# Moving two tiles' first rows forward, packing the router's products into fewer PSUM banks, and splitting the last store

## The chip, the cores and the metric

One core of a Trainium2 chip runs the kernel. The time is device microseconds of one execution; lower is better. The runs of the kernel before took 67.53, 67.71 and 67.74 us, median 67.71.

## The reference

x has 8 sequences of 128 tokens with 512 features, 1024 tokens in all. Two layers are added to x one after the other.

```
# layer 0: a base product and a gated low-rank one
base   = x @ W.T                                   # 512 x 512
logits = x @ Wr.T + 5 * one_hot(language_ids)      # 8 experts
topw, topi = top_k(logits, 2); gates = softmax(topw) spread over the 8 experts
h      = einsum('btd,erd->bter', x, A)             # 8 experts x rank 16 = 128
x      = x + base + 2 * einsum('bter,bte,eor->bto', h, gates, B)
# layer 1: weights corrected by eight int32 matrices
W1 = weight + einsum('i,ijk->jk', scale * wscale, wq) + dot(scale, len)
b1 = bias   + einsum('i,ij->j',   scale * bscale, bq) + dot(scale, len)
x  = x + x @ W1.T + b1
```

## The kernel before

The host transposes x, so that features lie on the 128 partitions: four rows k (128 features each) of two halves (512 tokens each). The identity of each residual is added into the weights. Every large product is done in split precision: an operand is rounded to `hi`, the rest is `lo`, and a product is three matmuls of 128x512, hi x hi, hi x lo and lo x hi (`mm3`, lines 509 to 512; `by_products`, 552 to 571, does the same with the three kinds in groups of four). ScalarE rounds (`split_x` 279, `split_y` 295, `split_w1` 300), VectorE subtracts (`x_low` 365, `w0_low`, `y_low` 442, `w1_low`), and each tells TensorE by a semaphore that counts.

Layer 0 has four output tiles m in each half, each summed over rows k in one PSUM bank: `L0_BANK` gives banks 0 to 3 for half 0 and 4, 5, 6, 0 for half 1. TensorE first runs six warm-up matmuls into bank 7, then row 0 of the router and low-rank product ("experts", `expert` at 528) for the first four token tiles, then rows 0, 1 and 2 of half 0 (`by_products`), then the experts of all eight token tiles in plain fp32 (136 columns, two matmul records for each call), then row 3 of half 0. The eight expert tiles use banks 4 to 7 in turn (`H_BANK`, 105), so half 1 of layer 0, in banks 4 to 6, starts only behind them. ScalarE copies each expert tile out (`evacuate`, 287), and TensorE waits for these copies where a bank is used again.

When all eight are out, VectorE routes (`route`, 407): bias, top 2, gates, and the gated products of half 0 and half 1 (434). TensorE does half 1's tile 0 meanwhile, transposes the gated products of half 0 (`transpose_hg`, 538), does tiles 1 and 2, adds the low-rank part of half 0 (`lora_step`), transposes half 1's, waits for the first y subtraction (whose bank 0 it uses again), and does tile 3 and the low-rank part of half 1. Then layer 1 follows in the same manner; its weights are built beside all this by VectorE from the int32 matrices, 32 steps of `add_delta` (393).

All loads are issued by SP in one order (lines 199 to 210): x0k0 (row 0 of the experts' weights and half of x's row 0), w0k0 (the rest of x's row 0 and the weights' row 0), rows 1 to 3 of weights and x of half 0, `agbe`, `small`, x of half 1 in two pieces of 512 KB, w1's first half, and the int32 pieces. The order of work on every engine is written out by hand; each engine runs its list in order and waits on semaphores.

The output has nine pieces, all stored by SP (211 to 216). The last, 128 partitions by 256 columns, is evicted by VectorE (504) and the eight before it by ScalarE (352).

Of the kernel before, what the change touches and what calls it, by code (L numbers as in the profile page):

```python
# [5 lines left out]
P = 128  # L6
BATCH = 8
SEQ = 128
D = 512
# [24 lines left out]
def cond_resid_kernel(nc, x0k0_t, w0k0_t, xw_t, x1_t, agbe_t, w1_t, wq_t, small_t, out_t):  # L34
# [10 lines left out]
    with ctx:  # L45
# [59 lines left out]
        H_BANK = [4 + n % 4 for n in range(TILES)]  # L105
# [12 lines left out]
        agbe_in = sem("agbe_in")  # L118
        x1_in = [sem(f"x1_in{j}") for j in range(2)]
# [4 lines left out]
        out_stored = sem("out_stored")  # L124

# [49 lines left out]

        def w0_of(k):
            return xw[:, k, 0 if k else 1, :]
# [7 lines left out]
        def _(sp):  # L185
# [14 lines left out]
            sp.dma_start(xwf[:, FIRST:AG + 2 * D], w0k0_t).then_inc(w0k0_in, 16)  # L200
            for k in range(1, KC):
# [3 lines left out]
            for j in range(2):  # L205
                sp.dma_start(x1[:, 2 * j:2 * j + 2, :], x1_t[j]).then_inc(x1_in[j], 16)
# [4 lines left out]
            for n, (h, o, c) in enumerate(OUT_PIECES):  # L211
                if n < len(OUT_PIECES) - 1:
# [3 lines left out]
                sp.dma_start(out_t[h, o, :, c], xw[:, o, h, c]).then_inc(out_stored, 16)  # L216
            sp.wait_ge(out_stored, 16 * len(OUT_PIECES))

# [57 lines left out]
        def _(act):  # L276
# [10 lines left out]
            def evacuate(n):  # L287
                act.wait_ge(tile_mm, n + 1)
                nc.scalar.copy(hx[:, n, :], bank[H_BANK[n]][:, 0:AG]).then_inc(hx_out, 1)  # L289
# [19 lines left out]
            for k in range(KC):  # L309
# [8 lines left out]
                nc.scalar.copy(w0_hi[:, k, c], w0_of(k)[:, c]).then_inc(w0_hi_s, 1)  # L318
            act.wait_ge(agbe_in, 16)
# [3 lines left out]
            for k in range(KC):  # L323
                act.wait_ge(x1_in[k // 2], 16)
                split_x(1, k)
            evacuate(0)
            act.wait_ge(shift_s, 1)
            add_shift(0)
            for n in range(1, TILES):
                evacuate(n)  # L330
# [18 lines left out]
            for n, (h, o, c) in enumerate(OUT_PIECES[:-1]):  # L349
# [3 lines left out]
                                     bias=b1[:, o:o + 1]).then_inc(out_s, 1)  # L353

        @block.vector
        def _(dve):
# [8 lines left out]
            def x_low(h, k):  # L365
                dve.wait_ge(x_hi, KC * h + k + 1)
# [40 lines left out]
            def route():  # L407
                dve.wait_ge(hx_out, TILES)
# [50 lines left out]
            w0_rows(0)  # L459
            dve.wait_ge(xw_in[1], 16)  # L460
# [9 lines left out]
            for k in range(KC):  # L470
                x_low(1, k)
            add_identity0()
            dve.wait_ge(wcoef_s, 1)
            for i in range(3):
                add_pair(0, i)
            route()
            for i in range(3, 5):
                add_pair(0, i)
# [29 lines left out]
        def _(pe):  # L508
# [9 lines left out]
            def l0_rows(k):  # L518
                pe.wait_ge(w0_lo_s, k + 1)
                pe.wait_ge(x_lo, k + 1)  # L520
# [174 lines left out]
```

## Time and profile before

| | |
|---|---|
| median of three runs | 67.71 us |
| the profiled execution | 66.97 us |
| its span, first to last instruction | 65.1 us |
| TensorE matmuls | 61.6 us busy, 95% |
| VectorE | 44.6 us busy, 68% |
| ScalarE | 26.1 us busy, 40% |
| GpSimd | 11.0 us busy, 17% |
| HBM read, written | 13.16 MB, 2.10 MB |

Times in the rows are microseconds from the span's start; PE is TensorE's matmuls, PEld its weight loads (which run beside the matmuls before them), DVE is VectorE, ACT ScalarE, POOL GpSimd, and SPq the SyncE queue that issues DMAs. L504 is line 504 of the kernel. In brackets stands how long the engine sat idle before the row and what ended that. A busy TensorE is one whose records cover the time; whether it is held up is seen from the distance of their starts.

### The profile page before, as it was taken

Reading aid. Unit: us, or ns where it says so; the run is one execution under the profiler, and the core shown is the slowest. Engines: PE = TensorE matmul, PEld = TensorE weight load, DVE = VectorE, ACT = ScalarE, POOL = GpSimd, SP = SyncE. Lnnn points to the kernel's source line nnn. Section 1 sums busy time; section 2 is a strip of 40 time slices with the busy share of each in tenths; the row PEclk is TensorE's granted clock in tenths of the full one; section 3 lists DMA queues with packets and bytes.
Section 4 is the critical chain, followed back from the end, with each engine's and each line's share of the span. In section 5 each row is a group of like instructions: output and inputs, shape, how many; then the busy total and the mean of one; then the engine's idle time right before and its main releaser. Section 6 shows DMA issues by size and latency. Waiting matters only on the chain.

```text
span 65.1 us, 895 instructions
## 1 busy us (share of the span) xinstructions
PE 61.6 (95%) x306; PEld 51.2 (79%) x306; DVE 44.6 (68%) x97; ACT 26.1 (40%) x51; POOL 11.0 (17%) x26
## 2 busy tenths in 40 slices
PE   5999999999999999999999999999999999999930
PEld 2288888889999888888888888888888888888920
DVE  0028699997997999999998999999999400000020
ACT  5341559799423100630099138200021306944700
POOL 5000353998200000000029205000000000000000
PEclk9999999999999999999999999999999999999999
DMA  0889999999999999999992000000000000794462
GB/s 0 263 323 342 364 375 413 413 425 435 425 438 423 413 415 440 413 428 433 423 403 96 0 0 10 0 0 0 0 0 0 0 0 0 273 371 161 170 233 81
DMA packets 4179, 15.30 MB, mean 235 GB/s; under 512 B 592, under 2 KB 976, under 8 KB 3280
## 3 DMA queue, kind: packets, MB, share of 16 engines
q1 hardware_dynamic: 4176, 15.26, 59.0%
q8 instruction: 2, 0.03, 0.2%
q14 instruction: 1, 0.01, 0.0%
HBM read 13.16 MB, written 2.10 MB: 234 GB/s over the span
## 4 chain that ended last, share of the span: by engine, by line
PE 95%; DVE 1%; issue 0%; DVEq 0%
PE bank L510 21%; PE bank L512 21%; PE bank L511 21%; PE bank L530 13%; PE bank L562 4%; PE bank L566 4%; PE bank L570 4%; PE bank L550 4%; PE bank L541 1%; DVE xwf L504 1%; DVEq L503 0%
## 5 line engine op out<-in xcount | busy, mean ns | idle before, releaser
L399 DVE SCALAR_TENSOR_TENSOR w<-wq,wcoef,w 128x512 f32<-128x512 int32 x32 | 21.8, 744 | 0.5 <-DMA wq<-wq_t 0.4
L510 PE MATMUL bank<-act_hi,w_hi 128*128 128x512 f32 (+1 forms) x56 | 21.2, 379 | 0.0
L512 PE MATMUL bank<-act_hi,w_lo 128*128 128x512 f32 (+1 forms) x56 | 21.0, 374 | 0.0
L511 PE MATMUL bank<-act_lo,w_hi 128*128 128x512 f32 (+1 forms) x56 | 20.9, 374 | 0.0
L512 PEld LDWEIGHTS bank<-act_hi,w_lo 128*128 128x128 f32 x56 | 10.5, 188 | 2.0
L510 PEld LDWEIGHTS bank<-act_hi,w_hi 128*128 128x128 f32 x56 | 10.6, 188 | 1.8
L511 PEld LDWEIGHTS bank<-act_lo,w_hi 128*128 128x128 f32 x56 | 10.5, 188 | 1.8
L504 DVE TENSOR_SCALAR xwf<-bank,b 128x256 f32<-128x256 f32 x1 | 0.5, 484 | 10.6 <-PE bank L512 10.6
L298 ACT CAST act_hi<-bank 128x512 fp32r<-128x512 f32 x8 | 4.6, 593 | 6.9 <-PE bank L512 6.6
L352 ACT ACTIVATE xwf<-bank,b 128x512 f32<-128x512 f32 (+1 forms) x8 | 5.2, 663 | 5.1 <-PE bank L512 5.1
L302 ACT CAST w_hi<-w 128x512 fp32r<-128x512 f32 x4 | 2.5, 623 | 8.8 <-DVE w L399 8.8
L445 DVE TENSOR_TENSOR act_lo<-bank,act_hi 128x512 fp32r<-128x512 f32 x8 | 5.4, 689 | 0.3 <-ACT act_hi L298 0.3
L265 POOL TENSOR_TENSOR w_lo<-w,w_hi 128x512 fp32r<-128x512 f32 x2 | 2.5, 1289 | 17.0 <-ACT w_hi L302 17.0
L284 ACT ACTIVATE w<-w,slen 128x1024 f32<-128x1024 f32 x2 | 2.3, 1151 | 3.9 <-DMA w<-w_t 3.9
L550 PE MATMUL bank<-const-bfloat16-1.0 128*128 128x512 bf16 x6 | 2.7, 626 | 0.8 <-PEq L684 0.8
L562 PE MATMUL bank<-act_hi,w_hi 128*128 128x512 f32 x12 | 3.5, 409 | 0.0
L530 PE MATMUL bank<-agbe,x 128*128 128x136 f32 x24 | 3.4, 279 | 0.0
L455 DVE CAST w_hi<-xwf 128x384 fp32r<-128x384 f32 x1 | 0.4, 360 | 4.4 <-DMA xwf<-w0k_t 4.4
L566 PE MATMUL bank<-act_lo,w_hi 128*128 128x512 f32 x12 | 3.2, 390 | 0.0
L570 PE MATMUL bank<-act_hi,w_lo 128*128 128x512 f32 x12 | 3.2, 390 | 0.0
L289 ACT COPY hx<-bank 128x136 f32<-128x136 f32 x8 | 2.1, 269 | 2.9 <-PE bank L530 2.9
L259 POOL TENSOR_TENSOR xwf<-xwf,ident 128x128 f32<-128x128 f32 x3 | 2.0, 652 | 7.0 <-DMA xwf<-xw_t 7.0
(67 smaller groups left out, 75.6 us busy)
## 6 DMA issues: line engine op xcount, KB each, us to landing
wq<-wq_t SPq DMA_DIRECT2D x7, 1024.0 KB, 14.4
out_t<-xwf SPq DMA_DIRECT2D x7, 256.0 KB, 2.1
xwf<-xw_t SPq DMA_DIRECT2D x3, 512.0 KB, 6.3
x<-x_t SPq DMA_DIRECT2D x2, 512.0 KB, 7.9
w<-w_t SPq DMA_DIRECT2D x2, 512.0 KB, 12.8
wq<-wq_t SPq DMA_DIRECT2D x2, 512.0 KB, 9.5
agbe<-agbe_t SPq DMA_DIRECT2D x1, 460.0 KB, 7.8
xwf<-w0k_t SPq DMA_DIRECT2D x1, 384.0 KB, 3.2
```

What stands on the lines that cost most here:

```text
L298: nc.scalar.copy(act_hi[:, Y_SLOT[h], m, :], bank[L0_BANK[h][m]][:, :]).then_inc(y_hi, 1)
L352: nc.scalar.activation(xw[:, o, h, c], bank[b][:, 0:c.stop - c.start], ACT.Identity, bias=b1[:, o:o + 1]).then_inc(out_s, 1)
L399: nc.vector.scalar_tensor_tensor(w1[:, q, c], wq[:, j % WQ_SLOTS, i % 2, c], wcoef[:, i:i + 1], w1[:, q, c], ALU.mult, ALU.add).then_inc(d ...
L445: nc.vector.tensor_tensor(act_lo[:, Y_SLOT[h], m, :], bank[L0_BANK[h][m]][:, :], act_hi[:, Y_SLOT[h], m, :].bitcast(fp32), ALU.subtract).t ...
L510: nc.tensor.matmul(dst, w_hi, a_hi, start=first, stop=False)
L511: nc.tensor.matmul(dst, w_hi, a_lo, start=False, stop=False)
L512: return nc.tensor.matmul(dst, w_lo, a_hi, start=False, stop=last)
L530: return nc.tensor.matmul(bank[H_BANK[n]][:, 0:AG], x_of(h, k)[:, c:c + P], ag_of(k), start=k == 0, stop=k == KC - 1)
L550: nc.tensor.matmul(bank[T_BANK][:, :], ones[:, 0:P], ones, start=True, stop=True)
L562: nc.tensor.matmul(bank[L0_BANK[0][m]][:, :], w0_hi[:, k, m * P:(m + 1) * P], act_hi[:, 0, k, :], start=k == 0, stop=False)
L566: nc.tensor.matmul(bank[L0_BANK[0][m]][:, :], w0_hi[:, k, m * P:(m + 1) * P], act_lo[:, 0, k, :], start=False, stop=False)
L570: nc.tensor.matmul(bank[L0_BANK[0][m]][:, :], w0_lo[:, k, m * P:(m + 1) * P], act_hi[:, 0, k, :], start=False, stop=False)
```

## The change

Three things change together.

1. Row 0 of x of half 1 is a transfer of its own (`x1k0_t`, 256 KB), issued third; half 1's other rows come as 256 KB and 512 KB where two pieces of 512 KB were. ScalarE rounds that row right after the weights' row 0, and VectorE subtracts right after its row 0 work. TensorE multiplies it into tiles 0 and 1 of half 1 (banks 4 and 5) between rows 0 and 1 of half 0, and skips row 0 in these tiles later. The semaphores' counts follow the new order of the rows (`ROW_ORDER`).
2. The expert tiles lie side by side in a bank, three, three and two (`H_GROUPS`), in banks 7, 6 and 7. Each group is copied out by one ScalarE instruction, after the first w1 shift, and only tile 6 waits for a copy. VectorE's step `add_delta(0, 3)` goes ahead of `route`.
3. The last piece of the output is stored as two halves of 64 partitions: one issued by SP, one by ScalarE.

```
--- before.py
+++ after.py
@@ -31,7 +31,7 @@
 FIRST = AG + D // 2

 
-def cond_resid_kernel(nc, x0k0_t, w0k0_t, xw_t, x1_t, agbe_t, w1_t, wq_t, small_t, out_t):
+def cond_resid_kernel(nc, x0k0_t, w0k0_t, x1k0_t, xw_t, x1_t, agbe_t, w1_t, wq_t, small_t, out_t):
     fp32 = mybir.dt.float32
     f32r = mybir.dt.float32r
     bf16 = mybir.dt.bfloat16
@@ -102,7 +102,12 @@

         bank = [ctx.enter_context(nc.psum_tensor(f"bank{i}", [P, TH], fp32)) for i in range(8)]
         L0_BANK = [[0, 1, 2, 3], [4, 5, 6, 0]]
-        H_BANK = [4 + n % 4 for n in range(TILES)]
+
+        EARLY = (0, 1)
+        ROW_ORDER = [(0, 0), (1, 0)] + [(0, k) for k in range(1, KC)] + [(1, k) for k in range(1, KC)]
+
+        H_GROUPS = [(0, 3), (3, 6), (6, TILES)]
+        H_GROUP_BANK = [7, 6, 7]
         T_BANK = 7
         L1_BANK = [[1, 2, 3, 7], [4, 5, 6]]
         LAST_BANK = [0, 1]
@@ -116,12 +121,14 @@
         x0k0_in = sem("x0k0_in")
         xw_in = [sem(f"xw_in{k}") for k in range(KC)]
         agbe_in = sem("agbe_in")
+        x1k0_in = sem("x1k0_in")
         x1_in = [sem(f"x1_in{j}") for j in range(2)]
         w1_in = [sem(f"w1_in{q}") for q in range(PAIRS)]
         wq_first_in = [sem(f"wq_first_in{i}") for i in range(2)]
         wq_in = [sem(f"wq_in{j}") for j in range(WQ_PIECES)]
         small_in = sem("small_in")
         out_stored = sem("out_stored")
+        last_half_stored = sem("last_half_stored")

 
         x_hi = sem("x_hi")
@@ -173,6 +180,10 @@
         def x_of(h, k):
             return xw[:, k, 1 if k else 0, :] if h == 0 else x1[:, k, :]

+        def rows_until(h, k):
+
+            return ROW_ORDER.index((h, k)) + 1
+
         def w0_of(k):
             return xw[:, k, 0 if k else 1, :]

@@ -198,23 +209,27 @@

             sp.dma_start(xwf[:, 0:FIRST], x0k0_t).then_inc(x0k0_in, 16)
             sp.dma_start(xwf[:, FIRST:AG + 2 * D], w0k0_t).then_inc(w0k0_in, 16)
+            sp.dma_start(x1[:, 0, :], x1k0_t).then_inc(x1k0_in, 16)
             for k in range(1, KC):
                 sp.dma_start(xw[:, k, :, :], xw_t[k - 1]).then_inc(xw_in[k], 16)
             sp.dma_start(agbe[:, :], agbe_t).then_inc(agbe_in, 16)
             sp.dma_start(small[:, :], small_t).then_inc(small_in, 16)
-            for j in range(2):
-                sp.dma_start(x1[:, 2 * j:2 * j + 2, :], x1_t[j]).then_inc(x1_in[j], 16)
+            sp.dma_start(x1[:, 1, :], x1_t[:, 0:D]).then_inc(x1_in[0], 16)
+            sp.dma_start(x1[:, 2:KC, :], x1_t[:, D:]).then_inc(x1_in[1], 16)
             for q in range(PAIRS):
                 sp.dma_start(w1[:, q, :], w1_t[q]).then_inc(w1_in[q], 16)
                 for j in range(q * QUADS, (q + 1) * QUADS):
                     load_wq(j)
             for n, (h, o, c) in enumerate(OUT_PIECES):
+
+                rows = slice(0, P) if n < len(OUT_PIECES) - 1 else slice(0, P // 2)
                 if n < len(OUT_PIECES) - 1:
                     sp.wait_ge(out_s, n + 1)
                 else:
                     sp.wait_ge(last_out_s, 1)
-                sp.dma_start(out_t[h, o, :, c], xw[:, o, h, c]).then_inc(out_stored, 16)
+                sp.dma_start(out_t[h, o, rows, c], xw[rows, o, h, c]).then_inc(out_stored, 16)
             sp.wait_ge(out_stored, 16 * len(OUT_PIECES))
+            sp.wait_ge(last_half_stored, 16)

         @block.gpsimd
         def _(pool):
@@ -284,9 +299,11 @@
                 nc.scalar.activation(w1[:, q, :], w1[:, q, :], ACT.Identity,
                                      bias=shift).then_inc(w1_shifted, 1)

-            def evacuate(n):
-                act.wait_ge(tile_mm, n + 1)
-                nc.scalar.copy(hx[:, n, :], bank[H_BANK[n]][:, 0:AG]).then_inc(hx_out, 1)
+            def evacuate(g):
+                a, b = H_GROUPS[g]
+                act.wait_ge(tile_mm, g + 1)
+                nc.scalar.copy(hx[:, a:b, :].rearrange("p t c -> p (t c)"),
+                               bank[H_GROUP_BANK[g]][:, 0:(b - a) * AG]).then_inc(hx_out, 1)

             def split_hgT(h):
                 act.wait_ge(hgT_mm, h + 1)
@@ -316,18 +333,20 @@

                 c = slice(k * P, (k + 1) * P) if k < 2 else slice(0, D)
                 nc.scalar.copy(w0_hi[:, k, c], w0_of(k)[:, c]).then_inc(w0_hi_s, 1)
+                if k == 0:
+                    act.wait_ge(x1k0_in, 16)
+                    split_x(1, 0)
             act.wait_ge(agbe_in, 16)
             act.wait_ge(small_in, 16)
             nc.scalar.copy(sif[:, :], si[:, :]).then_inc(sif_s, 1)
             nc.scalar.copy(be_hi[:, :], be).then_inc(be_hi_s, 1)
-            for k in range(KC):
+            for k in range(1, KC):
                 act.wait_ge(x1_in[k // 2], 16)
                 split_x(1, k)
-            evacuate(0)
             act.wait_ge(shift_s, 1)
             add_shift(0)
-            for n in range(1, TILES):
-                evacuate(n)
+            for g in range(len(H_GROUPS)):
+                evacuate(g)
             act.wait_ge(gap_s, 1)
             for j, sign in ((0, -1.0), (1, 1.0)):
                 nc.scalar.activation(wts[:, :, j], gap[:, :], ACT.Sigmoid, scale=sign).then_inc(wts_s, 1)
@@ -351,6 +370,10 @@
                 b = L1_BANK[h][o] if n < LAST_PIECE else LAST_BANK[n - LAST_PIECE]
                 nc.scalar.activation(xw[:, o, h, c], bank[b][:, 0:c.stop - c.start], ACT.Identity,
                                      bias=b1[:, o:o + 1]).then_inc(out_s, 1)
+            h, o, c = OUT_PIECES[-1]
+            rows = slice(P // 2, P)
+            act.wait_ge(last_out_s, 1)
+            act.dma_start(out_t[h, o, rows, c], xw[rows, o, h, c]).then_inc(last_half_stored, 16)

         @block.vector
         def _(dve):
@@ -363,7 +386,7 @@
                 dve.wait_ge(dve_step, steps[0])

             def x_low(h, k):
-                dve.wait_ge(x_hi, KC * h + k + 1)
+                dve.wait_ge(x_hi, rows_until(h, k))
                 nc.vector.tensor_tensor(act_lo[:, h, k, :], x_of(h, k), act_hi[:, h, k, :].bitcast(fp32),
                                         ALU.subtract).then_inc(x_lo, 1)

@@ -405,7 +428,7 @@
                 add_delta(2 * q + 1, i)

             def route():
-                dve.wait_ge(hx_out, TILES)
+                dve.wait_ge(hx_out, len(H_GROUPS))
                 link(nc.vector.tensor_tensor(lg[:, :, :], hx[:, :, ER:AG], lbias[:, :, :], ALU.add))
                 for n in range(TILES):
                     last = nc.vector.max(top[:, n, :], lg[:, n, :])
@@ -457,6 +480,7 @@
             nc.vector.tensor_tensor(w0_of(0)[:, 0:P], w0_of(0)[:, 0:P], ident[:, :], ALU.add).then_inc(w0_diag0, 1)
             dve.wait_ge(w0_first_hi, 1)
             w0_rows(0)
+            x_low(1, 0)
             dve.wait_ge(xw_in[1], 16)
             nc.vector.tensor_copy(w0_hi[:, 1, 2 * P:D], w0_of(1)[:, 2 * P:D]).then_inc(w0_second_hi, 1)
             nc.vector.tensor_copy(w0_hi[:, 1, 0:P], w0_of(1)[:, 0:P]).then_inc(w0_second_hi, 1)
@@ -467,15 +491,16 @@
             language_bias()
             dve.wait_ge(be_hi_s, 1)
             nc.vector.tensor_tensor(be_lo[:, :], be, be_hi[:, :].bitcast(fp32), ALU.subtract).then_inc(be_lo_s, 1)
-            for k in range(KC):
+            for k in range(1, KC):
                 x_low(1, k)
             add_identity0()
             dve.wait_ge(wcoef_s, 1)
             for i in range(3):
                 add_pair(0, i)
+            add_delta(0, 3)
             route()
-            for i in range(3, 5):
-                add_pair(0, i)
+            add_delta(1, 3)
+            add_pair(0, 4)
             hgT_low(0)
             for i in range(5, NW):
                 add_pair(0, i)
@@ -517,7 +542,7 @@

             def l0_rows(k):
                 pe.wait_ge(w0_lo_s, k + 1)
-                pe.wait_ge(x_lo, k + 1)
+                pe.wait_ge(x_lo, rows_until(0, k))
                 for m in range(KC):
                     l0_step(0, m, k)

@@ -527,13 +552,18 @@

             def expert(n, k):
                 h, c = n // TPH, (n % TPH) * P
-                return nc.tensor.matmul(bank[H_BANK[n]][:, 0:AG], x_of(h, k)[:, c:c + P], ag_of(k),
-                                        start=k == 0, stop=k == KC - 1)
+                g = [a <= n < b for a, b in H_GROUPS].index(True)
+                a, b = H_GROUPS[g]
+
+                return nc.tensor.matmul(bank[H_GROUP_BANK[g]][:, (n - a) * AG:(n - a + 1) * AG],
+                                        x_of(h, k)[:, c:c + P], ag_of(k),
+                                        start=k == 0 and n == a, stop=k == KC - 1 and n == b - 1)

             def experts(n, first=0):
                 for k in range(first, KC):
                     last = expert(n, k)
-                last.then_inc(tile_mm, 1)
+                if any(n == b - 1 for a, b in H_GROUPS):
+                    last.then_inc(tile_mm, 1)

             def transpose_hg(h):
                 pe.wait_ge(hg_s, h + 1)
@@ -551,7 +581,7 @@

             def by_products(k, order):

-                pe.wait_ge(x_hi, k + 1)
+                pe.wait_ge(x_hi, rows_until(0, k))
                 for m in order:
                     if k > 1 or m == k:
                         pe.wait_ge(w0_hi_s, k + 1)
@@ -561,7 +591,7 @@
                         pe.wait_ge(w0_first_hi, 1)
                     nc.tensor.matmul(bank[L0_BANK[0][m]][:, :], w0_hi[:, k, m * P:(m + 1) * P], act_hi[:, 0, k, :],
                                      start=k == 0, stop=False)
-                pe.wait_ge(x_lo, k + 1)
+                pe.wait_ge(x_lo, rows_until(0, k))
                 for m in order:
                     nc.tensor.matmul(bank[L0_BANK[0][m]][:, :], w0_hi[:, k, m * P:(m + 1) * P], act_lo[:, 0, k, :],
                                      start=False, stop=False)
@@ -577,6 +607,11 @@
                     pe.wait_ge(w0k0_in, 16)
                 expert(n, 0)
             by_products(0, (1, 2, 3, 0))
+
+            pe.wait_ge(x_hi, rows_until(1, 0))
+            pe.wait_ge(x_lo, rows_until(1, 0))
+            for m in EARLY:
+                l0_step(1, m, 0)
             by_products(1, (2, 3, 0, 1))
             by_products(2, range(KC))
             pe.wait_ge(agbe_in, 16)
@@ -585,18 +620,18 @@
             for j in range(2):
                 pe.wait_ge(x1_in[j], 16)
             for n in range(TPH, TILES):
-                pe.wait_ge(hx_out, n - 3)
+                if n == H_GROUPS[2][0]:
+                    pe.wait_ge(hx_out, 1)
                 experts(n)
             l0_rows(3)

-            pe.wait_ge(hx_out, 5)
             pe.wait_ge(x_lo, 2 * KC)
-            for k in range(KC):
+            for k in range(1, KC):
                 l0_step(1, 0, k)
-            pe.wait_ge(hx_out, TILES)
+            pe.wait_ge(hx_out, len(H_GROUPS))
             pe.wait_ge(ident_s, 1)
             transpose_hg(0)
-            for k in range(KC):
+            for k in range(1, KC):
                 l0_step(1, 1, k)
             for k in range(KC):
                 l0_step(1, 2, k)
@@ -665,8 +700,9 @@
     arrays = {
         "x0k0_t": first[:, :FIRST],
         "w0k0_t": first[:, FIRST:],
+        "x1k0_t": x[:, 1, 0],
         "xw_t": np.stack([w0, x[:, 0]], axis=2)[:, 1:].transpose(1, 0, 2, 3),
-        "x1_t": x[:, 1].reshape(P, 2, 2, TH).transpose(1, 0, 2, 3),
+        "x1_t": x[:, 1, 1:].reshape(P, -1),
         "agbe_t": np.concatenate([ag[:, 1:].reshape(P, -1), be], axis=1),
         "w1_t": rows_on_partitions(np.asarray(L1_cond_weight).T).reshape(P, PAIRS, PD).transpose(1, 0, 2),

```

## Rows read from the trace of the kernel before

**Rows 1.** The page's part 4: share of the chain that ended last, by engine.

```profile
PE 95%; DVE 1%; issue 0%; DVEq 0%
```

**Rows 2.** The chain that ended last in order of time: start, duration, what.

```profile
8.50 0.91 PE bank L562 x4
...
13.95 6.49 PE bank L530 x56
...
62.49 0.48 DVE xwf L504
```

**Rows 3.** Waits of TensorE's weight loads: us in total, times, longest.

```profile
PEld bank L550 <- issue: 1.8, 5, 0.7
PEld bank L530 <- DMA xwf<-x0k_t: 0.8, 1, 0.8
```

**Rows 4.** Timeline of the weight loads, 3.3 to 12.5 us: start, duration, what.

```profile
3.37 2.01 PEld L530 LDWEIGHTS bank<-xwf 128*128 128x128 f32 x8 [0.79 <-DMA xwf<-x0k_t]
...
8.11 0.87 PEld L562 LDWEIGHTS bank<-act_hi,w_hi 128*128 128x128 f32 x4
...
10.83 0.87 PEld L562 LDWEIGHTS bank<-act_hi,w_hi 128*128 128x128 f32 x4
```

**Rows 5.** Timeline of ScalarE, 3.3 to 12.5 us.

```profile
4.41 0.41 ACT L308 CAST act_hi<-xwf 128x256 fp32r<-128x256 f32 x1 [0.66 <-DMA xwf<-w0k_t]
5.01 0.30 ACT L318 CAST w_hi<-xwf 128x128 fp32r<-128x128 f32 x1 [0.19 <-DVE xwf L457]
7.08 0.62 ACT L280 CAST act_hi<-xwf 128x512 fp32r<-128x512 f32 x1 [1.77 <-DMA xwf<-xw_t]
...
8.47 0.62 ACT L280 CAST act_hi<-xwf 128x512 fp32r<-128x512 f32 x1 [0.44 <-DMA xwf<-xw_t]
9.46 0.62 ACT L318 CAST w_hi<-xwf 128x512 fp32r<-128x512 f32 x1 [0.37 <-POOL xwf L259]
```

**Rows 6.** Timeline of VectorE, 3.3 to 12.5 us.

```profile
7.08 0.29 DVE L461 CAST w_hi<-xwf 128x256 fp32r<-128x256 f32 x1 [0.86 <-DMA xwf<-xw_t]
```

**Rows 7.** DMA issues: KB each, median us from issue to landing; the first one.

```profile
xwf<-x0k_t SPq DMA_DIRECT2D x1, 196.0 KB, 2.6
```

**Rows 8.** Timeline of ScalarE, 12.3 to 29 us.

```profile
14.99 1.15 ACT L284 ACTIVATE w<-w,slen 128x1024 f32<-128x1024 f32 x1
...
20.47 0.27 ACT L289 COPY hx<-bank 128x136 f32<-128x136 f32 x1 [0.65 <-PE bank L530]
...
26.60 1.15 ACT L284 ACTIVATE w<-w,slen 128x1024 f32<-128x1024 f32 x1 [3.94 <-DMA w<-w_t]
27.65 0.57 ACT L293 CAST hgT_hi<-bank 128x512 fp32r<-128x512 f32 x1
```

**Rows 9.** Timeline of VectorE, 19 to 37 us.

```profile
19.88 1.41 DVE L399 SCALAR_TENSOR_TENSOR w<-wq,wcoef,w 128x512 f32<-128x512 int32 x2 [0.44 <-DMA wq<-wq_t]
21.21 0.22 DVE L409 TENSOR_TENSOR lg<-hx,lbias 128x64 f32<-128x64 f32 x1
...
24.36 1.29 DVE L434 TENSOR_TENSOR hg<-hx,gates 128x512 f32<-128x512 f32 x2
...
28.26 0.69 DVE L439 TENSOR_TENSOR hgT_lo<-bank,hgT_hi 128x512 fp32r<-128x512 f32 x1
...
33.50 1.37 DVE L445 TENSOR_TENSOR act_lo<-bank,act_hi 128x512 fp32r<-128x512 f32 x2
35.18 1.29 DVE L445 TENSOR_TENSOR act_lo<-bank,act_hi 128x512 fp32r<-128x512 f32 x2 [0.31 <-ACT act_hi L298]
```

**Rows 10.** Timeline of the weight loads around the two groups of transposes.

```profile
25.51 0.59 PEld L541 LDWEIGHTS bank<-ident,hg 128*128 128x128 f32 x4
...
34.72 0.19 PEld L510 LDWEIGHTS bank<-act_hi,w_hi 128*128 128x128 f32 x1
```

**Rows 11.** DMA issues of the output: seven stores, and the last one alone.

```profile
out_t<-xwf SPq DMA_DIRECT2D x7, 256.0 KB, 2.1
...
out_t<-xwf SPq DMA_DIRECT2D x1, 128.0 KB, 1.7
```

More of the change, by code:

```diff
@@ L104, in cond_resid_kernel @@
         L0_BANK = [[0, 1, 2, 3], [4, 5, 6, 0]]
-        H_BANK = [4 + n % 4 for n in range(TILES)]
+        EARLY = (0, 1)
+        ROW_ORDER = [(0, 0), (1, 0)] + [(0, k) for k in range(1, KC)] + [(1, k) for k in range(1, KC)]
+        H_GROUPS = [(0, 3), (3, 6), (6, TILES)]
+        H_GROUP_BANK = [7, 6, 7]
         T_BANK = 7
@@ L204, in _ @@
             sp.dma_start(small[:, :], small_t).then_inc(small_in, 16)
-            for j in range(2):
-                sp.dma_start(x1[:, 2 * j:2 * j + 2, :], x1_t[j]).then_inc(x1_in[j], 16)
+            sp.dma_start(x1[:, 1, :], x1_t[:, 0:D]).then_inc(x1_in[0], 16)
+            sp.dma_start(x1[:, 2:KC, :], x1_t[:, D:]).then_inc(x1_in[1], 16)
             for q in range(PAIRS):
@@ L353, in _ @@
                                      bias=b1[:, o:o + 1]).then_inc(out_s, 1)
+            h, o, c = OUT_PIECES[-1]
+            rows = slice(P // 2, P)
+            act.wait_ge(last_out_s, 1)
+            act.dma_start(out_t[h, o, rows, c], xw[rows, o, h, c]).then_inc(last_half_stored, 16)
         @block.vector
@@ L459, in _ @@
             w0_rows(0)
+            x_low(1, 0)
             dve.wait_ge(xw_in[1], 16)
@@ L469, in _ @@
             nc.vector.tensor_tensor(be_lo[:, :], be, be_hi[:, :].bitcast(fp32), ALU.subtract).then_inc(be_lo_s, 1)
-            for k in range(KC):
+            for k in range(1, KC):
                 x_low(1, k)
@@ L475, in _ @@
                 add_pair(0, i)
+            add_delta(0, 3)
             route()
-            for i in range(3, 5):
-                add_pair(0, i)
+            add_delta(1, 3)
+            add_pair(0, 4)
             hgT_low(0)
@@ L529, in expert @@
                 h, c = n // TPH, (n % TPH) * P
-                return nc.tensor.matmul(bank[H_BANK[n]][:, 0:AG], x_of(h, k)[:, c:c + P], ag_of(k),
-                                        start=k == 0, stop=k == KC - 1)
+                g = [a <= n < b for a, b in H_GROUPS].index(True)
+                a, b = H_GROUPS[g]
+                return nc.tensor.matmul(bank[H_GROUP_BANK[g]][:, (n - a) * AG:(n - a + 1) * AG],
+                                        x_of(h, k)[:, c:c + P], ag_of(k),
+                                        start=k == 0 and n == a, stop=k == KC - 1 and n == b - 1)
             def experts(n, first=0):
@@ L535, in experts @@
                     last = expert(n, k)
-                last.then_inc(tile_mm, 1)
+                if any(n == b - 1 for a, b in H_GROUPS):
+                    last.then_inc(tile_mm, 1)
             def transpose_hg(h):
@@ L579, in _ @@
             by_products(0, (1, 2, 3, 0))
+            pe.wait_ge(x_hi, rows_until(1, 0))
+            pe.wait_ge(x_lo, rows_until(1, 0))
+            for m in EARLY:
+                l0_step(1, m, 0)
             by_products(1, (2, 3, 0, 1))
```

52 lines of the change are left out of this document (32 added, 20 removed).

## The prediction

> **What bounds the kernel now.** I read the chain that ended last first: TensorE holds 95% of the span [rows 1]. Its pieces in order of time show whether that is work or waiting: four 128x512 matmuls take 0.91 us, so 0.227 us each, and the 56 expert matmuls take 6.49 us, 0.116 us each [rows 2]. Both rhythms hold through the whole stretch that the change touches. The waits of the weight loads, which start TensorE's every step, are the second view: 0.8 us for the first transfer and 1.8 us between the six warm-up matmuls, and none after them [rows 3]. So from about 5.8 us to the last eviction TensorE issues back to back, and the only other things on the path are the start (the first transfer is used at 3.37 [rows 4]) and the end: the last eviction on VectorE, 62.49 to 62.97 [rows 2], then the store issued at 63.0 that lands 1.7 us later [rows 11].
>
> The sum is therefore short: what does the change take out of a gapless TensorE (nothing, as it stands in this trace), which new gaps can it open, and what does it do to the last 1.7 us.
>
> **Part 1: the matmuls.** Moved, not removed: six matmuls of half 1 (two tiles, three products each) go from the later block to between row 0 and row 1 of half 0. Count before and after is the same, so they cost 0 in sum. They shift what lies between: everything from half 0's row 1 to the end of its row 3 comes 6 x 0.227 = 1.36 us later. In half 1's first tile three are then missing (shift 0.68 us left), in its second three more (shift 0).
>
> *Can they start?* They need x row 0 of half 1 loaded, rounded and subtracted. TensorE gets to them where row 1's loads start now, 8.11 [rows 4]. The transfer ahead, w0k0, is used at 4.41, and the next, 512 KB, at 7.08 [rows 5]: 2.67 us for 512 KB, so 256 KB about 1.33 us, landing at about 5.75 (the rate of the early stretch, an estimate). ScalarE ends its cast before it at 5.31, and casts a 128x512 row in 0.62 us [rows 5]: 6.4. VectorE has been free since 7.08 - 0.86 = 6.22 [rows 6], and its subtraction takes about 0.69 us, as the pair at 33.50 shows (1.37 for two) [rows 9]: 7.1, 1.0 us ahead of 8.11. Bounds: no stall at 5.75; if the 256 KB took the full 2.67 us, 7.08 + 0.62 + 0.69 = 8.4, a stall of 0.3 us. I take 0, since half the bytes are nearer to half the time.
>
> *Row 1 and later.* SP issues one more DMA, ahead of three row loads, agbe and small; those land later by up to 1.33 us, more likely 0.7 (the next 512 KB ends ScalarE's wait at 8.47, 1.4 us behind 7.08 [rows 5]; half of it is 0.7). Row 1's cast then ends at 7.70 + 0.7 = 8.4 (worst 9.03); TensorE wants it at 8.11 + 1.36 = 9.47. Row 2's weights: 9.46 + 0.62 + 0.7 = 10.8 against 10.83 + 1.36 = 12.19 [rows 4, 5]. Both margins grow (row 1's from 0.41 to 1.07). The remaining x rows end at the same byte of the queue as before, so w1's first half lands when it did, and the shift at 14.99 that waits for it stays [rows 8]; small's later landing puts 0.7 us on POOL's short chain, which ends at the same moment, about 14.5, still ahead of it. Cost 0; above it at worst the 0.3 already named.
>
> **Part 2: experts three tiles to a bank.** Eight evictions of 136 columns (0.27 us) become three of 408, 408 and 272. A 512-column copy out of PSUM takes 0.57 us [rows 8], so a line through both gives 0.17 + 0.00079 x columns: 0.49, 0.49, 0.38 us. ScalarE is not on the path; but the last one is now what starts the routing. Before, the last expert's copy started at 20.47 and ended at 20.74, and VectorE began to route at 21.21, held by its own two delta steps [rows 8, 9]. Now the copy starts at 20.47 + 1.36 = 21.83 and ends at 22.21: routing starts at 22.25, 1.04 us later (0.04 for the semaphore, an estimate). The seventh delta step, moved ahead of it, fills 0.66 of these (21.21 to 21.87); the wait in between stops nothing but VectorE.
>
> *Transposes of half 0.* The first product for them is ready at 24.36 + 0.69 = 25.05 now [rows 9]; then at 26.09. TensorE reaches them at 25.51 now [rows 10], with the shift of 0.68 left at 26.19. Margin 0.10 us, less some 0.05 for the semaphore. No stall, by a hair. It is the tightest place of the change: every 0.1 us that routing is later than my sum is 0.1 us on the path, in full, behind the margin. Bounds: if the 272-column copy cost as much as two of 136 (0.55), 0.16 later, stall 0.1; if it cost 0.27, none. I take 0.
>
> *Half 0's y and the slot it frees.* ScalarE's cast of the transposes waits behind the second w1 shift (26.60 to 27.75), whose data land then, and stays at 27.65 to 28.22 [rows 8]. On VectorE the second product ends 1.04 later, then three delta steps and not four: the subtraction at 28.26 starts at 28.26 + 1.04 - 0.66 = 28.6. All behind it moves by up to 0.37: the first y subtraction, 33.50 + 0.69 = 34.19 now, ends at 34.55, and TensorE, whose shift is 0 by now, wants it at 34.72 [rows 9, 10]. Margin 0.17. The third y subtraction already waits for ScalarE by 0.3 us, and takes up nearly all of the lateness there. Cost 0, with a bound of 0.1.
>
> **Part 3: the last store.** 128 KB from SP becomes two of 64 KB, from SP and ScalarE, both after the same eviction. A 256 KB store takes 2.0 to 2.1 us from issue to landing, the 128 KB one 1.7 [rows 11]: 0.3 us for 128 KB, mostly fixed time. Upper gain: if each half ran as if alone, 0.15 us. Lower: 0, if the two share everything and the same 128 KB have to pass. Below nothing: ScalarE's queue has moved nothing before, and the trace shows only one such first use, SP's: 196 KB in 2.6 us, 0.7 above what the 256 KB and 128 KB stores make of that size (about 1.9) [rows 7, 11]. It was a read beside starting engines, so I keep it as a rival. I take a gain of 0.08, the middle.
>
> The Trainium skill (DMA: Bandwidth & Descriptors, "Rules for kernel authors") speaks against this part: of two transfers to disjoint partition halves it says not to bother, since both spread over the same 16 engines and only issue time is saved. By that rule the gain would be 0 and the time 67.71; by the rows above it is 0.08.
>
> **Sum.** The profiled execution took 66.97 us: span 65.10 and 1.87 around it. 66.97 + 0 + 0 - 0.08 = 66.89. The median of the runs shown is 67.71, 0.74 above; I carry the difference over: 67.63. A change below 0.3% (0.2 us) can't be told from none in a measurement of this kernel, so the forecast is "same".
>
> **Rivals.**
> *A, hidden stalls go.* The runs shown are 0.74 us above the profiled one, and the trace doesn't say where. If in them row 1 lands later than its margin of 0.41 allows, TensorE stalls at 8.11 in a way that this trace doesn't show; after the change the margin is 1.07, so up to 0.66 us would go. For it: row 1's transfer took 2.67 us where later ones of its size take 1.4, so this landing can move. Against it: the profile has none of it, and the difference may as well lie outside the span. Time 67.71 - 0.35 - 0.08 = 67.28, chance 0.21.
> *B, the transposes become the wait (slower).* Place: TensorE's first transpose of half 0 at 26.19; it decides as soon as its product is ready later than that. For it: 0.05 us of margin and a chain of some fifteen short VectorE steps and a ScalarE round trip in front. Price: lateness beyond the margin, one for one, and the same again at 34.72 if VectorE is 0.17 later. With routing 0.4 us later than my sum: +0.35 - 0.08, 67.98. Chance 0.10.
> *C, ScalarE's first store is slow (slower).* The last semaphore comes from a queue not used before. Price by the first SP transfer 0.7, less what the smaller size saves: +0.5, 68.2. Decides if it lands over 1.7 us after its issue. Chance 0.07.
> *D, the early row is late.* Stall up to 0.3 at 8.11, giving 67.9; it begins if it lands after about 6.7. Chance 0.05.
> Forecast 0.57.
>
> **Range and chances.** Within the forecast, 67.47 to 67.83 (part 3 from 0.2 to nothing, copies 0.1 off). To leave out no more than 2 in 10 the range has to take in most of A and B: 67.20 to 67.95. Faster by over 0.3% (under 67.51): A's 0.21, and 0.06 of the forecast, 0.27. Slower (over 67.91): most of B and C and half of D, 0.17. Within: 0.56.
>
> **What would show it.** After the change: no idle time of the weight loads at about 8.1 or 9.5; the six moved matmuls starting at about 8.1; the last expert copy at about 21.8 and routing at 22.25; the transposes' first load at 26.19 and no wait before it; the last eviction at 62.49 as now; the last store's landing 1.55 to 1.7 us after its issue. I am wrong if TensorE shows a gap between 5.8 and 62, if the last eviction starts more than 0.1 us from 62.49, or if the median moves over 0.2 us while the profiled span does not.

## The result and the profile after

The changed kernel is slower: 68.09 us in the median of 22 runs, against 67.62 us for the kernel before in 22 runs. The ratio is 1.0125, with a 95% interval of 1.0094 to 1.0157, so 0.84 us (0.63 to 1.06). The medians are over all executions, while the ratio leaves out the slow ones (over 1.5% above the fastest of their kernel), so here and below a ratio can differ from that of the two medians. I had forecast 67.63 us and no change. The profiled execution took 68.05 us with a span of 66.02 us: 2.03 us lie around the span, where they were 1.87.

The chain that ended last, by engine, then by line (the page's part 4):

```profile
PE 82%; DMA 8%; DVE 2%; SPq 1%; ACT 1%; issue 1%; DVEq 0%
PE bank L535 21%; PE bank L537 21%; PE bank L536 21%; PE bank L558 10%; DMA x<-x1k_t 8%; PE bank L592 3%; PE bank L600 3%; PE bank L596 3%; PE bank L571 1%; DVE act_lo L390 1%; ACT act_hi L295 1%; DVE xwf L529 1%; SPq L211 1%; SPq L210 1%; DVEq L528 0%
```

Before, TensorE held 95% of it [rows 1]. Now the early x row's transfer stands in it. The chain in order of time (start, duration, what) shows where:

```profile
1.65 5.37 DMA x<-x1k_t
7.04 0.63 ACT act_hi L295
7.70 0.70 DVE act_lo L390
8.53 0.47 PE bank L535
```

It is issued at 1.65, lands at 7.02, is rounded by 7.66 and subtracted by 8.39. TensorE's matmuls around that point (timeline: start, duration, what, and in brackets the idle time and its cause):

```profile
5.14 1.18 PE L592 MATMUL bank<-act_hi,w_hi 128*128 128x512 f32 x4
6.16 1.08 PE L596 MATMUL bank<-act_lo,w_hi 128*128 128x512 f32 x4
7.08 1.08 PE L600 MATMUL bank<-act_hi,w_lo 128*128 128x512 f32 x4
8.53 0.47 PE L535 MATMUL bank<-act_hi,w_hi 128*128 128x512 f32 x1 [0.38 <-DVE act_lo L390]
...
9.99 1.09 PE L592 MATMUL bank<-act_hi,w_hi 128*128 128x512 f32 x4
```

Twelve matmuls from 5.14 on: the next could start at 8.00, and starts at 8.53 (the records' 0.38 counts from the end of the last one). In this execution TensorE came there 0.34 us earlier than before, since its first matmuls changed to the faster pace earlier. So of the 0.54 us gap 0.20 us are left against before. The first matmul behind the gap takes 0.31 us instead of 0.23, so row 1 starts at 9.99 where 8.34 + 1.36 = 9.70 was due: all the rest of TensorE's work is 0.3 us late, to the last eviction.

The end (timeline: the last eviction and ScalarE's store):

```profile
62.81 0.48 DVE L529 TENSOR_SCALAR xwf<-bank,b 128x256 f32<-128x256 f32 x1 [10.64 <-PE bank L537]
63.33 0.55 ACTq L376 DMA_DIRECT2D out_t<-xwf  x1
```

and the two halves of the last store (DMA issues: KB each, us from issue to landing):

```profile
out_t<-xwf SPq DMA_DIRECT2D x1, 64.0 KB, 2.0
out_t<-xwf ACTq DMA_DIRECT2D x1, 64.0 KB, 2.3
```

The eviction is 0.32 us later than before (62.49 [rows 2]). The last landing is 2.25 us behind its issue, in the trace from 63.33 to 65.58, where the whole piece took 1.7 [rows 11]. So of the 1.08 us between the two profiled executions 0.32 come from the early stage, 0.54 from the store, 0.06 from the end of the program and 0.16 from outside the span. Which of these are in every execution is for the experiments.

### The profile page after: what moved, and what is told of

Read it like the earlier page. It is cut to its first block, busy times and chain, and to the rows that moved or that the text cites. A ratio compares the mean times of both kernels' runs of the same rounds, so it can differ in the third digit from the quotient of the medians.

```text
span 66.0 us, 893 instructions
## 1 busy us (share of the span) xinstructions
PE 61.5 (93%) x306; PEld 50.8 (77%) x306; DVE 44.6 (68%) x97; ACT 25.7 (39%) x46; POOL 11.4 (17%) x26
## 4 chain that ended last, share of the span: by engine, by line
PE 82%; DMA 8%; DVE 2%; SPq 1%; ACT 1%; issue 1%; DVEq 0%
PE bank L535 21%; PE bank L537 21%; PE bank L536 21%; PE bank L558 10%; DMA x<-x1k_t 8%; PE bank L592 3%; PE bank L600 3%; PE bank L596 3%; PE bank L571 1%; DVE act_lo L390 1%; ACT act_hi L295 1%; DVE xwf L529 1%; SPq L211 1%; SPq L210 1%; DVEq L528 0%
## 5 line engine op out<-in xcount | busy, mean ns | idle before, releaser
L390 DVE TENSOR_TENSOR act_lo<-x,act_hi 128x512 fp32r<-128x512 f32 x4 | 2.6, 701 | 1.5 <-ACT act_hi L295 1.5
L295 ACT CAST act_hi<-x 128x512 fp32r<-128x512 f32 x4 | 2.4, 620 | 2.3 <-DMA x<-x1k_t 1.8
```

Of the source, the lines that this page charges most:

```text
L295: nc.scalar.copy(act_hi[:, h, k, :], x_of(h, k)).then_inc(x_hi, 1)
L390: nc.vector.tensor_tensor(act_lo[:, h, k, :], x_of(h, k), act_hi[:, h, k, :].bitcast(fp32), ALU.subtract).then_inc(x_lo, 1)
```

## The experiments

Ratios are to the kernel before, run beside it on the same chip, with 95% intervals. In the code, `...` marks lines left out. My theory after the result was: the split store costs 0.5 to 0.7 us, the late early row the rest. The first rival: the whole loss is the early stage.

**Part 3 undone.** The kernel after with the last piece stored whole by SP.

```
-                rows = slice(0, P) if n < len(OUT_PIECES) - 1 else slice(0, P // 2)
+                rows = slice(0, P)
...
-            sp.wait_ge(last_half_stored, 16)
...
-            act.dma_start(out_t[h, o, rows, c], xw[rows, o, h, c]).then_inc(last_half_stored, 16)
```

> The kernel after with part 3 undone: the last piece is stored by SP alone, in one transfer. Theory (two causes: the early x row lands 1.3 us late on one of 16 engines, and the split store lands later): the end is 1.7 us behind the last eviction again instead of 2.25, so 0.5 to 0.7 us of the loss are gone and the kernel is 0.0 to 0.4 us above the one before; a gap of TensorE before the six moved matmuls stays. Rival (the whole loss comes from the early stage): no change against after, still 0.8 us above before.

Measured: 67.15 us, ratio 0.995 (0.990 to 1.000). The loss is gone, though the gap is still there in the profile (TensorE's matmuls):

```profile
6.94 1.08 PE L595 MATMUL bank<-act_hi,w_lo 128*128 128x512 f32 x4
8.33 0.47 PE L530 MATMUL bank<-act_hi,w_hi 128*128 128x512 f32 x1 [0.31 <-DVE act_lo L385]
```

Four matmuls from 6.94 end their turn at 7.86, and the next waits until 8.33. The whole store lands 1.7 us behind its issue again. So part 3 carries the loss, and the gap does not make the kernel with parts 1 and 2 slower than before.

**Part 3 alone.** The kernel before, its last store split as in the change.

```
-                sp.dma_start(out_t[h, o, :, c], xw[:, o, h, c]).then_inc(out_stored, 16)
+                rows = slice(0, P) if n < len(OUT_PIECES) - 1 else slice(0, P // 2)
+                sp.dma_start(out_t[h, o, rows, c], xw[rows, o, h, c]).then_inc(out_stored, 16)
...
+            rows = slice(P // 2, P)
+            act.wait_ge(last_out_s, 1)
+            act.dma_start(out_t[h, o, rows, c], xw[rows, o, h, c]).then_inc(last_half_stored, 16)
```

> The kernel before with part 3 alone. Theory: 0.5 to 0.7 us slower than before, by the last landing alone (2.2 to 2.3 us behind the issue, not 1.7); no gap in TensorE. Rival: within 0.2 us of before.

Measured: 67.94 us, ratio 1.0104 (1.0058 to 1.0151), so 0.70 us (0.39 to 1.01). Its two stores, SP's line first, then ScalarE's:

```profile
L218 SPq DMA_DIRECT2D out_t<-xwf x1: 525/525/525, 63.7 to 63.7; - x1
...
DMA to landing us min/median/max: 2.0/2.0/2.0
...
L360 ACTq DMA_DIRECT2D out_t<-xwf x1: 554/554/554, 63.7 to 63.7; - x1
...
DMA to landing us min/median/max: 2.3/2.3/2.3
```

The landings are as expected, and the same figures as in the profile after. Not expected is the issue: 0.53 and 0.55 us, where SP's whole stores take 0.33. Not expected either is a gap of TensorE ahead of row 1, for I had written that there would be none. This is the wait of its weight loads (us, times, longest):

```profile
PEld bank L569 <- ACT act_hi L283: 1.3, 1, 1.3
```

Row 1 landed at 8.15 in this execution, and its first matmul starts at 8.85 where 7.83 was due. The execution took 68.47 us, 0.53 above the median. Its loads and their order are those of before, so the split does not cause this gap.

The parts do not add up exactly: -0.5% for parts 1 and 2 and +1.0% for part 3 make +0.5%, and the whole change measured +1.25%. The intervals are wide enough for that (each of the two is half a per cent to either side), and parts 1 and 2 came out at +0.1% when they were measured again below. Which of it is chance is not shown.

The packets in the traces show where in the store the time goes. The whole store of the kernel before is issued at 63.00; its first packet starts 0.84 us later, the packets take 0.52 us, and the last part lands 0.36 behind them. SP's half in the kernel after has its first packet 1.17 us behind its issue, takes 0.46 us for half the bytes, and lands 0.36 behind them. For ScalarE's half these are 1.46, 0.44 and 0.35. So the halves are late because they start late, and they gain next to nothing for their size.

**The last piece from ScalarE's queue alone.**

```
-            for n, (h, o, c) in enumerate(OUT_PIECES):
...
+            for n, (h, o, c) in enumerate(OUT_PIECES[:-1]):
...
+            act.wait_ge(last_out_s, 1)
+            act.dma_start(out_t[h, o, :, c], xw[:, o, h, c]).then_inc(last_half_stored, 16)
```

> The kernel before, its last piece stored whole by ScalarE's queue and by nobody else. If the late landing comes from ScalarE's queue itself (its first transfer), it lands 2.2 us or more behind its issue, and the kernel is about 0.5 us slower. If it comes from two queues being issued at the same moment, it lands after 1.7 us, the issue takes 0.33 us as SP's does, and the time is that of before.

Measured: 67.46 us, ratio 1.005 (1.0007 to 1.0094).

```profile
L355 ACTq DMA_DIRECT2D out_t<-xwf x1: 372/372/372, 63.2 to 63.2; - x1
...
DMA to landing us min/median/max: 1.7/1.7/1.7
```

My rival C, a first transfer that is slow because its queue is new, falls: ScalarE's first transfer lands in 1.75 us. But the kernel is still slower by some 0.3 us. About half of it lies outside the span; the rest I can't place. Over all runs of a kernel, the median of the time less the span is 1.87 us for the kernel before and 1.79 for the one above with one store; it is 2.04 here, 1.99 in the split store and 2.03 in the kernel after.

**Part 2 alone.** The kernel before with experts packed three to a bank and the delta step moved.

```
-        H_BANK = [4 + n % 4 for n in range(TILES)]
+        H_GROUPS = [(0, 3), (3, 6), (6, TILES)]
+        H_GROUP_BANK = [7, 6, 7]
...
-            for n in range(1, TILES):
-                evacuate(n)
+            for g in range(len(H_GROUPS)):
+                evacuate(g)
```

> The kernel before with part 2 alone: expert tiles three to a bank, copied out in three instructions, one delta step ahead of the routing. Loads, order of the matmuls and the last store as before. All theories: within 0.2 us of before and no gap in TensorE; routing starts about when it did or 0.1 us later. If it is slower, part 2 has a cost that the profile after hides.

Measured: 67.11 us, ratio 0.9956 (0.9908 to 1.0003): no cost. But its profile has a gap that I had not expected, ahead of row 1. The waits of its weight loads (us, times, longest):

```profile
PEld bank L580 <- ACT act_hi L291: 0.6, 1, 0.6
```

This is a wait that the order of loads of before can have, as in part 3 alone: row 1 landed at 7.99 here, not at 7.06, and its first matmul starts 0.33 us later than due. (This execution took 67.72 us, 0.6 above the median.) So the gapless TensorE that I predicted from was one draw.

**The second queue, used earlier.** The kernel before, with the piece ahead of the last stored by ScalarE, 1.5 us before SP stores the last.

```
+                if n == LAST_PIECE:
+                    continue
...
+            act.wait_ge(out_s, len(OUT_PIECES) - 1)
+            act.dma_start(out_t[h, o, :, c], xw[:, o, h, c]).then_inc(act_stored, 16)
```

> The kernel before, with the last piece stored whole by SP and the piece ahead of it (128 KB, issued 1.5 us earlier) by ScalarE's queue, so the second queue is used but never at the same moment as SP's. Theory (a queue that is used at all costs 0.2 us outside the span, and only two issues at once lengthen the landing): the last store lands 1.7 us behind its issue, the span is that of before, the time lies 2.0 to 2.1 us above the span instead of 1.8 to 1.9, ratio 1.002 to 1.004. Rival (the 0.2 us outside the span are chance): no difference anywhere.

Measured: 67.66 us, ratio 1.0044 (0.9989 to 1.0099). The last store (DMA issues) is as quick as before:

```profile
out_t<-xwf ACTq DMA_DIRECT2D x1, 128.0 KB, 1.9
out_t<-xwf SPq DMA_DIRECT2D x1, 128.0 KB, 1.7
```

Time less span is 2.04 us in the median of its 12 runs, against 1.86. So a second queue costs about 0.18 us even when it is not used at the same moment as the first. The interval of the ratio reaches to 1, but these medians tell the two sorts apart in every kernel of this study: 1.78 to 1.87 with one queue, 1.99 to 2.07 with two. Among the one-queue kernels those with part 2 lie at 1.78 to 1.81 and the others at 1.86 to 1.87, so measured against its like the second queue costs between 0.12 us (part 3 alone, 1.99 against 1.87) and 0.24 (the kernel after, 2.03 against 1.79). Single executions overlap: one of part 3 alone lies at 1.76.

**Halves from one queue.** The kernel before, both halves of 64 partitions issued by SP.

```
...
+            for rows in (slice(0, P // 2), slice(P // 2, P)):
+                sp.dma_start(out_t[h, o, rows, c], xw[rows, o, h, c]).then_inc(out_stored, 16)
```

> The kernel before, its last piece stored as the same two halves of 64 partitions, both issued by SP one after the other. If the loss comes from two queues at once, each issue takes 0.33 us again and the second half lands 1.6 to 1.7 us behind its own issue, 0.3 to 0.5 us later than the whole piece did; nothing outside the span. If halving itself makes a store slow, it lands 2.0 us or more behind its issue.

Measured: 68.10 us in the median, ratio 1.0041 (0.9985 to 1.0096), which says little. The profile says more:

```profile
L219 SPq DMA_DIRECT2D out_t<-xwf x2: 526/556/587, 62.7 to 63.2; - x2
...
DMA to landing us min/median/max: 2.0/2.0/2.1
```

This is the second outcome that I had named: there is no second queue here, and a half takes 0.53 us (the second 0.59) to issue and 2.0 to land. Its first packet starts 1.17 us behind the issue, as in the kernel after. A store of 64 partitions is slower than one of 128 partitions with twice the bytes. Time less span is 1.86, as before. One thing does not fit: in this trace the second half lands 2.62 us behind the first issue, 0.9 later than the whole piece would, and the ratio's interval ends at 0.64 us. That is not explained.

**Halves by columns.** The kernel before, both queues at once, but each half is 128 partitions by 128 columns.

```
+                    c = slice(TH // 2, TH // 2 + P)
                 sp.dma_start(out_t[h, o, :, c], xw[:, o, h, c]).then_inc(out_stored, 16)
...
+            c = slice(TH // 2 + P, TH)
...
+            act.dma_start(out_t[h, o, :, c], xw[:, o, h, c]).then_inc(last_half_stored, 16)
```

> The kernel before with the last piece stored as two halves of 128 columns and all 128 partitions, by SP and ScalarE at once. Theory (a transfer of 64 partitions is the slow one: 0.53 us to issue and 2.0 us to land, against 0.33 and 1.7 for 128): now both issues take 0.33 to 0.37 us and land 1.6 to 1.8 us behind them; only the 0.2 us outside the span remain, ratio 1.002 to 1.005. Rival (two queues at once slow each other): the later half lands 2.0 us or more behind its issue again, ratio 1.008 or more.

Measured: 67.64 us, ratio 1.0045 (0.9992 to 1.0098). Its two stores, SP's line first:

```profile
L218 SPq DMA_DIRECT2D out_t<-xwf x1: 333/333/333, 64.8 to 64.8; - x1
...
DMA to landing us min/median/max: 1.7/1.7/1.7
...
L360 ACTq DMA_DIRECT2D out_t<-xwf x1: 372/372/372, 64.8 to 64.8; - x1
...
DMA to landing us min/median/max: 1.9/1.9/1.9
```

Issues are back at 0.33 and 0.37 us, and SP's first packet starts 0.84 us behind its issue, as that of the whole piece. SP's half lands no sooner than the whole 128 KB did, and ScalarE's 0.1 to 0.15 us later. So the loss of part 3 has three terms: about 0.3 us for 64 partitions (2.0 against 1.7, with and without a second queue), 0.25 us more on ScalarE's half (2.25; by columns it is 0.15, so part of it goes with the slow shape), and 0.12 to 0.24 us outside. That is about 0.7 us, as part 3 alone measured. Why a store of 64 partitions starts later is not shown.

**The early row in another order of use.** The kernel after with one store; the four of the six moved matmuls that need only the rounded row come first.

```
             pe.wait_ge(x_hi, rows_until(1, 0))
+            for m in EARLY:
+                w = slice(m * P, (m + 1) * P)
+                nc.tensor.matmul(bank[L0_BANK[1][m]][:, :], w0_hi[:, 0, w], act_hi[:, 1, 0, :],
+                                 start=True, stop=False)
+                nc.tensor.matmul(bank[L0_BANK[1][m]][:, :], w0_lo[:, 0, w], act_hi[:, 1, 0, :],
+                                 start=False, stop=False)
             pe.wait_ge(x_lo, rows_until(1, 0))
             for m in EARLY:
-                l0_step(1, m, 0)
+                w = slice(m * P, (m + 1) * P)
+                nc.tensor.matmul(bank[L0_BANK[1][m]][:, :], w0_hi[:, 0, w], act_lo[:, 1, 0, :],
+                                 start=False, stop=False)
```

> The kernel after with one store (as e1_one_store), and the six moved matmuls in another order: the four that need only the rounded row first, the two that need the rest behind them, each behind its own wait. Theory (the gap ahead of them is the late 16th part of the early row plus two conversions): 0.65 us less to wait for, so the gap of 0.3 to 0.5 us goes or shrinks to below 0.1, and the kernel is 0.2 to 0.4 us faster than e1_one_store. Rival (the gap has another cause, or is given back later): same as e1_one_store.

Measured: 66.91 us, ratio 0.9955 (0.9913 to 0.9997), the same as with the old order of use (0.995), so not the gain of 0.2 to 0.4 us that I expected. There is no gap in its profile, but that execution could not have had one with the old order either: the row landed at 6.76, was subtracted by 8.12, and TensorE came only at 8.42.

**The early row behind row 1**, loads and matmuls both.

```
-            sp.dma_start(x1[:, 0, :], x1k0_t).then_inc(x1k0_in, 16)
             for k in range(1, KC):
                 sp.dma_start(xw[:, k, :, :], xw_t[k - 1]).then_inc(xw_in[k], 16)
+                if k == 1:
+                    sp.dma_start(x1[:, 0, :], x1k0_t).then_inc(x1k0_in, 16)
...
+            by_products(1, (2, 3, 0, 1))
             pe.wait_ge(x_hi, rows_until(1, 0))
...
-            by_products(1, (2, 3, 0, 1))
```

> The kernel after with one store, but half 1's row 0 loaded behind half 0's row 1, and the six matmuls between rows 1 and 2. Theory (the third transfer is the one that ends late on one engine): now row 1 is hit again and its gap comes where it came before, 0 to 1 us by the execution, none ahead of the six; same as the kernel before or the packed one within 0.3 us. Rival (only the early row is ever late): no gap at all, 0.3 to 0.5 us faster than e1_one_store.

Measured: 67.12 us, ratio 0.9989 (0.9954 to 1.0024). The wait is back at row 1 (waits of the weight loads):

```profile
PEld bank L588 <- ACT act_hi L295: 0.9, 1, 0.9
```

So it is the third load, whichever it is, that can land late: row 1 at 7.77 here, the early row at 7.02 in the kernel after. Over all the profiles, a gap behind it stands in three of the nine in which row 1 is the third load (part 3 alone, part 2 alone, and this one: 1.02, 0.33 and 0.69 us by the matmuls' starts), and in two of the five in which the early row is.

**Three versions side by side** on one chip: one store, one store with the other order of use, and packing alone.

> The same kernel as e1_one_store, beside the two next ones on one chip. Theory: the gap ahead of the six moved matmuls costs 0.2 to 0.5 us in most executions, so it is 0.1 to 0.3 us slower than e11_hi_first_b. Rival: the two are the same.

> The same kernel as e6_hi_first. Theory: fastest of the three, 0.3 to 0.5 us below the kernel before, no gap of TensorE of more than 0.1 us between 6 us and the end. Rival: within 0.1 us of e10_one_store_b and e12_packed_b, so the moved matmuls change nothing that can be measured.

> The same kernel as e4_packed_only, which keeps the order of loads and matmuls of before. Theory: 0 to 0.2 us below before, above e11_hi_first_b; a gap ahead of row 1 in the executions in which its transfer ends late on one engine. Rival (packing itself is worth 0.3 us, and the early row nothing): as fast as e11_hi_first_b.

Measured: 67.01, 67.01 and 67.42 us; ratios 1.0011 (0.9967 to 1.0054), 1.0011 (0.9961 to 1.0061) and 0.9987 (0.9927 to 1.0047). The rival holds: the three can't be told from each other or from the kernel before, and the 0.2 to 0.5 us that I gave the gap do not show. None of the three profiles has a gap at these places; in the first, the early row landed at 5.63. The 0.5% of the first comparisons did not come again, so there is no version here that I can call faster than the kernel before.

## Why the prediction was wrong

**Part 3, the failing step.** I gave the split a gain of 0.08 us, between 0 and 0.15, from the slope of two sizes [rows 11]: 0.3 us less for 128 KB less. Both sizes had 128 partitions. The change halved the partitions, and that slope says nothing of it: the half took 0.3 us more, not 0.15 less. The column halves, where the slope should have held, show that it did not either (1.7 and 1.9 us for 64 KB). Measured in place of -0.08: +0.70 (0.39 to 1.01), about 0.3 for the shape, 0.25 for ScalarE's half and the rest outside the span.

**Rival C** had the right place and sign, at a chance of 0.07 and a price of 0.5. Its reason was wrong. I took the 2.6 us of SP's first transfer [rows 7] for the price of a new queue; ScalarE's first took 1.75. What makes the store late is its shape, and what a new queue costs lies outside the span, where I had no term at all (0.12 to 0.24 us measured): I carried the 1.87 us over unchanged.

**The rule of the Trainium skill** that I weighed (DMA: Bandwidth & Descriptors, "Rules for kernel authors": two transfers to disjoint partition halves aren't worth it, they share the same 16 engines) gave 0 for this part. It was nearer than my rows, and right in its advice; the measured price is still 0.70 us above what it would make. The trace agrees as far as each half lands in 16 parts, as the whole does.

**Part 1, can they start.** The step that failed is the landing: I scaled 2.67 us for 512 KB [rows 5] down to 1.33 for 256 KB, and took the upper bound of 7.08 for unlikely. In the trace after, fifteen of the transfer's sixteen parts land between 4.64 and 5.56, and the last at 7.02. The 2.67 us were not a rate but for 0.9 us one late part (before, fifteen parts of row 1 had landed by 6.18 and the last came at 7.06), and a smaller transfer has it too. Rival D with its 0.3 us was this case; its start at 6.7 was right. In the other profiles it lands at 6.81, with a gap, and at 6.76, 5.63 and 5.24, without one. This step failed in the profiled execution, but the 0.70 us come without it.

**Rival A** was right in its mechanism. Row 1's landing does move (from 6.66 to 8.15 us over nine profiles), and two kernels with the old order of loads show waits of 0.6 and 1.3 us for it where the profile I read has none. What fails is the price of 0.35 us: the new order has a wait of its own from the same late part. Parts 1 and 2 with one store came out at 0.995 and 1.0011, against 0.9956 and 0.9987 for part 2 alone. That the two orders trade one wait for the other is my reading; what is shown is that they don't differ by more than about 0.6%.

**Part 2 and the narrow places** held to a few hundredths. The copies of 408 and 272 columns and the routing behind them (ScalarE's timeline, then VectorE's):

```profile
20.30 0.50 ACT L305 COPY hx<-bank 128x408 f32<-128x408 f32 x1 [2.05 <-PE bank L558]
22.15 0.39 ACT L305 COPY hx<-bank 128x272 f32<-128x272 f32 x1 [1.35 <-PE bank L558]
...
22.57 0.23 DVE L432 TENSOR_TENSOR lg<-hx,lbias 128x64 f32<-128x64 f32 x1 [0.24 <-ACT hx L305]
...
25.73 1.29 DVE L457 TENSOR_TENSOR hg<-hx,gates 128x512 f32<-128x512 f32 x2
```

I had 0.49 and 0.38 us for the copies, and 22.25 for the routing; with the 0.32 us by which TensorE is late, 22.57. The first product is ready at 25.73 + 0.69 = 26.42, and the transposes' loads (weight loads' timeline) come without a wait:

```profile
26.54 0.56 PEld L571 LDWEIGHTS bank<-ident,hg 128*128 128x128 f32 x4
27.07 0.19 PEld L535 LDWEIGHTS bank<-act_hi,w_hi 128*128 128x128 f32 x1
```

That is 26.19 + 0.35, with the margin of 0.1 us that I had worked out, so rival B did not happen. The second narrow place (34.72 before [rows 10]) comes at 35.04, 0.32 later like all the rest.

**The range.** 67.20 to 67.95 held neither 68.09 nor the ratio: from 67.71 it ended 0.24 us above, while my own rival C stood at 68.2. I had cut it off for its small chance.

## What to carry to other kernels

Read the cost of a DMA from rows of its own shape: bytes scale neither the issue nor the landing when the number of partitions changes, and halving a short last store over two queues made it later, not earlier. A transfer lands when its latest of sixteen parts does, so an early transfer's duration is not a rate, and a margin behind it should be judged against the latest landing of its neighbours. Look at the time around the span too: a change can put 0.2 us there that no view of the span shows.

## What the runs showed of the hardware

- A store of 64 partitions by 256 columns takes 0.53 us to issue and 2.0 us to land on SP's queue; 128 partitions by 256 columns take 0.33 and 1.7, and 128 by 128 columns the same 0.33 and 1.7. The first packet starts 1.17 us behind the issue with 64 partitions, and 0.84 us with 128, of 256 or of 128 columns. Why was not settled.
- Using ScalarE's DMA queue beside SP's adds 0.12 to 0.24 us outside the span: medians of 1.99 to 2.07 us in five kernels against 1.78 to 1.87 in six.
- In the third load the last of the sixteen parts lands behind the middle one by 2.2 us in the kernel after, 1.5 in the kernel before, 2.4 in part 3 alone, and only 0.35 in the repeated kernel with the other order of use. In some profiles one part is late (by 1.46 us behind the next in the kernel after), in others up to three (7.40, 7.89 and 7.99 in part 2 alone). The lateness mostly carries over to the next loads. What holds the parts up is open.
- TensorE's first matmuls change to their faster pace at another moment in each execution, while the granted clock stands at 1.00 in these stretches. In the kernel with column halves (span 67.1 us), the 128x512 matmuls from 6.65 to 8.36 start 0.43 us apart, and from 8.73 on 0.23 us apart; the granted clock reads 1.00 from 5.6 to 8.6 and from 8.7 to 12. In the kernel after they are 0.23 us apart from 5.46 on. So here the granted clock does not show the slower pace.

```profile
6.07 2.07 PE L569 MATMUL bank<-act_hi,w_hi 128*128 128x512 f32 x4
7.93 1.41 PE L573 MATMUL bank<-act_lo,w_hi 128*128 128x512 f32 x4
```
